# Attention with a delta rule: 16x16 blocks inverted by halves, work moved from VectorE to GpSimd and ScalarE

### What is the reference?

```python
def step(S, ch):
    Q, K, V, bt = ch
    Kb = K * bt
    Vb = V * bt
    A = jnp.eye(C, dtype=dt) + jnp.tril(jnp.einsum('bhcd,bhed->bhce', Kb, K), -1)
    T = solve_triangular(A.astype(jnp.float32), jnp.broadcast_to(I32, A.shape), lower=True).astype(dt)
    W = T @ Kb
    U = T @ Vb
    St = S.swapaxes(-1, -2)
    mid = U - W @ St
    O = Q @ St + jnp.einsum('bhcd,bhed->bhce', Q, K) * M @ mid
    S_new = S + mid.swapaxes(-1, -2) @ K
    return (S_new, O)
```

### Which lines change?

- GpSimd inverts the two 8x8 diagonal halves of every 16x16 block together, row by row (1 + 12 instructions), and gets the lower left 8x8 quarter as a product of three 8x8 matrices, twice 4 instructions (multiply, and a tree of three adds). With the turned copy that is 22 instructions for 30 before.
- VectorE no longer scales the inverse. The inverse stays unscaled in one of two buffers by turns (`inverses`), and GpSimd multiplies beta into the remainder (`remainder_scaled`).
- The off-diagonal blocks at 32 and 64 are written by ScalarE into the unscaled inverse, VectorE's two functions for it go.
- The order of calls changes in the bodies of all five engines; in the queue of SyncE the weights of the next expert layer wait for `mid_done` in place of `tc_ready`, and are asked for ahead of the residual of the last step.

The diff, without the declarations of buffers and semaphores and the order of ScalarE's calls:

```diff
@@ -957,13 +967,14 @@
         i32 = sb("i32", [P, 2, 2, P])
         x32 = sb("x32", [P, 2, 2, H * 2 * SB])
         tt = sb("tt", [P, H, P // 2])
-        tc = sb("tc", [P, 2, H, P])
+        tb = sb("tb", [P, 2, H, P])
+        inverses = (raw_w[:, 4608:5632].rearrange("p (s h t) -> p s h t", s=2, h=H), tb[:])
         state = sb("state", [P, 2, PR, P])
         mid = sb("mid", [P, 2, H, P])
...
@@ -1124,7 +1135,7 @@
                 hold(sq_ready, NS)
                 for h in range(2):
-                    hold(tc_ready[h], NS)
+                    hold(mid_done[h], NS)
                 load_experts(sp, kept.stage, fresh, w_loaded)
             def spread_blocks(g):
...
@@ -1162,13 +1173,11 @@
             def body(f, g, t, s, u, v):
                 if g:
                     spread_blocks(g)
+                    take_blocks(g)
+                if s and isinstance(s[0], int) and s[0] == NS - 1:
+                    load_weights()
                 if s:
                     load_residual(s)
-                if s and isinstance(s[0], int) and s[0] == NS - 1:
-                    load_weights()
-                if g:
-                    take_blocks(g)
-                if s:
                     store_result(s)
                 if v and v[1] == 1:
                     load_batch(v)
...
@@ -1404,11 +1414,11 @@
                 m, par, _ = st
                 for s in range(2):
                     pe.wait_ge(r_ready[s], m + 1)
-                    pe.wait_ge(tc_ready[s], m + 1)
+                    pe.wait_ge(tu_whole[s], m + 1)
                     for h in range(H):
                         r = h // 2
-                        last = pe.matmul(sc[:, s, h * P:(h + 1) * P], tc[:, s, h, :], vn[:, par, s, r * P:(r + 1) * P],
+                        last = pe.matmul(sc[:, s, h * P:(h + 1) * P], inverses[par % 2][:, s, h, :], vn[:, par, s, r * P:(r + 1) * P],
                                          start=(h == 0), stop=True, skip_group_check=True)
                     last.then_inc(mid_done[s], 1)
...
@@ -1456,45 +1466,45 @@
             def body(f, g, t, s, u, v):
+                if t and isinstance(t[0], int) and t[0] == 0:
+                    column_sums()
                 if g:
                     if isinstance(g[0], int) and g[0] == 0:
                         pe.wait_ge(masks, 1)
                         pe.wait_ge(zeroed, 1 + ZEROED)
                     gram(g, 0)
-                if s:
-                    state_in(s, v)
                 if f:
                     x_turn(f)
                 if s:
                     out_in(s)
+                    state_in(s, v)
                 if g:
                     gram(g, 1)
+                if f:
+                    qkv(f, 0)
                 if s:
                     mids(s)
-                if f:
-                    qkv(f, 0)
-                if s:
                     outputs(s)
+                if f:
+                    beta_rows(f)
                 if t:
                     first_products16(t)
                 if f:
                     qkv(f, 1)
-                if t and isinstance(t[0], int) and t[0] == 0:
-                    column_sums()
                 if s:
                     state_out(s)
                 if t:
                     second_products16(t)
                 if f:
-                    beta_rows(f)
+                    qkv(f, 2)
+                if t:
+                    first_products32(t)
+                if f:
+                    beta_turn(f)
+                if s:
+                    out_turn(s)
                 if u:
                     gate_turn(u)
-                if t:
-                    first_products32(t)
-                if s:
-                    out_turn(s)
-                if f:
-                    qkv(f, 2)
                 if t:
                     second_products32(t)
                 if s:
@@ -1503,8 +1513,6 @@
                     first_products64(t)
                 if u:
                     gate_products(u, v)
-                if f:
-                    beta_turn(f)
                 if v and v[1] == 3:
                     positions(v, u)
                 if t:
...
@@ -1620,35 +1628,6 @@
                                   tp[:, 0, :].rearrange("p (i c) -> p i c", i=4),
                                   same32[:].unsqueeze(1).broadcast_to([P, 4, P]), ALU.mult).then_inc(x32_ready, 1)
-            def second_out32(t):
-                m, par, _ = t
-                dve.wait_ge(u32_done, m + 1)
-                for j in range(2):
-                    first, second = slice(64 * j, 64 * j + 32), slice(64 * j + 32, 64 * j + 64)
-                    dve.tensor_scalar(tu[first].rearrange("p s h t -> p (s h) t")[:, :, second],
-                                      tp[first, 0, 0:2 * P].rearrange("p (g c) -> p g c", c=32), -1.0, None, ALU.mult)\
-                       .then_inc(tu_ready, 1)
-
-            def second_out64(t):
-                m, par, _ = t
-                half = slice(0, P // 2)
-                for s in range(2):
-                    dve.wait_ge(tc_part, 2 * m + s + 1)
-                    dve.wait_ge(u64_done, m + 1)
-                    dve.scalar_tensor_tensor(tc[half, s, :, P // 2:],
-                                             tp[half, s, 0:2 * P].rearrange("p (h t) -> p h t", h=H), -1.0,
-                                             cc[half, par, s, :].unsqueeze(2).broadcast_to([P // 2, H, P // 2]),
-                                             ALU.mult, ALU.mult).then_inc(tc_ready[s], 1)
-
-            def scale_inverse(t):
-                m, par, _ = t
-                for s in range(2):
-                    dve.wait_ge(tu_part, 4 * (m + 1))
-                    dve.wait_ge(tu_ready, 2 * (m + 1))
-                    wait(dve, mid_done[s], m)
-                    dve.tensor_tensor(tc[:, s], tu[:, s], cc[:, par, s, :].unsqueeze(2).broadcast_to([P, H, P]),
-                                      ALU.mult).then_inc(tc_part, 1)
-
             def remainder(st):
                 m, par, _ = st
@@ -1656,7 +1635,7 @@
                     dve.wait_ge(ks_done[s], m + 1)
                     dve.wait_ge(vn_ready, m + 1)
                     dve.tensor_tensor(vn[:, par, s, :], vn[:, par, s, :], sc[:, s, 0:DM], ALU.subtract)\
-                       .then_inc(r_ready[s], 1)
+                       .then_inc(rest_ready, 1)
             def state_add(st):
                 m = st[0]
@@ -1841,7 +1820,7 @@
                 for s in range(2):
                     dve.memset(state[:, s], 0.0).then_inc(s_ready[s], 1)
-                for buf in (mid[:], n16[:], i16[:], i32[:], tu, n32[:]):
+                for buf in (mid[:], n16[:], i16[:], i32[:], *inverses, n32[:]):
                     dve.memset(buf, 0.0).then_inc(zeroed, 1)
                 for buf in (picked, upto2, upto4, upto8):
                     dve.memset(buf[:, :, 0:GB], 0.0).then_inc(zeroed, 1)
...
@@ -1859,74 +1838,69 @@
                     gram_out(g, 0)
                 if f:
                     x_low(f)
-                    history(f)
-                    if isinstance(f[0], int) and f[0] == 0:
-                        clear_buffers()
                 if s:
                     remainder(s)
+                if f:
+                    history(f)
                 if g:
                     gram_out(g, 1)
-                if t and isinstance(t[0], int) and t[0] == 0:
-                    column_sums_out()
-                if v and v[1] == 3:
-                    gate_scores(v)
                 if v and v[1] == 2:
                     gate_second(v)
+                if more:
+                    norm_stats(after(f))
                 if v and v[1] == 1:
                     gate_norm(v)
                 if u:
                     gate_stats(u)
+                if f:
+                    conv(f, 0, 1)
+                if v and v[1] == 3:
+                    gate_scores(v)
+                if s:
+                    out_norm(s)
+                if f:
+                    conv(f, 0, 2, 3)
+                if t:
+                    first_out16(t)
+                if f:
+                    if isinstance(f[0], int) and f[0] == 0:
+                        clear_buffers()
                 if v and v[1] == 3:
                     gate_row_ends(v)
-                if v and v[1] == 1:
-                    gate_first(v)
-                if more:
-                    norm_stats(after(f))
-                if f:
-                    conv(f, 0, 1)
-                if s:
-                    out_norm(s)
-                if t:
-                    first_out16(t)
-                if f:
-                    conv(f, 0, 2, 3)
                 if s:
                     state_add(s)
                 if t:
                     second_out16(t)
-                if more:
-                    norm_in(after(f))
+                if t and isinstance(t[0], int) and t[0] == 0:
+                    column_sums_out()
+                if f:
+                    conv(f, 1, 1, 2)
```

(197 more changed lines are left out.)

11 lines of the change are left out of this document (4 added, 7 removed).

### Where does the old version spend its time?

How to read it: one execution, slowest core, us unless ns; L and a number is a source line. 1 busy time by engine, 2 the same in 40 slices (tenths; PEclk the granted TensorE clock), 3 DMA queues, 4 the chain that set the end, 5 groups by cost and what they waited for, 6 DMA issues and landing times. The chain is left out here.

```text
span 1630.8 us, 36945 instructions
## 1 busy us (share of the span) xinstructions
PE 1349.6 (83%) x11688; PEld 1254.0 (77%) x11688; DVE 1239.3 (76%) x3235; ACT 875.4 (54%) x1725; POOL 986.3 (60%) x1719
## 2 busy tenths in 40 slices
PE   6674994994579999898999999999999761995996
PEld 6673994994468888887888888888888761995896
DVE  6664772674669999999999999999999645673574
ACT  2123773771446666656566566565666412772673
POOL 4762773675346566676675866866767622475366
PEclk6656997997779999999999999999999975998898
DMA  7426976661011213122212221222222245885682
GB/s 207 154 102 189 312 250 243 219 234 51 10 30 38 58 36 78 37 77 55 70 45 75 64 75 39 75 65 58 56 74 59 68 117 150 259 273 183 247 280 91
DMA packets 224026, 195.90 MB, mean 120 GB/s; under 512 B 105556, under 2 KB 186714, under 8 KB 223840
## 3 DMA queue, kind: packets, MB, share of 16 engines
q1 hardware_dynamic: 190560, 117.21, 26.0%
q0 software_dynamic: 24576, 67.94, 11.4%
q10 hardware_dynamic: 8704, 8.39, 1.7%
HBM read 103.68 MB, written 96.10 MB: 123 GB/s over the span
## 5 line engine op out<-in xcount | busy, mean ns | idle before, releaser
L1563 DVE SCALAR_TENSOR_TENSOR raw_w<-attn_raw,taps,raw_w 128x256 f32<-128x256 f32 x576 | 252.0, 495 | 18.1 <-ACT raw_w L1971 16.4
L468 PE MATMUL ffn_both<-ws,ffn_xhi 128*128 x1152 | 203.9, 289 | 0.5
L2225 POOL TENSOR_TENSOR attn_inv<-attn_inv,attn_term 64x14 f32<-64x14 f32 (+6 forms) x448 | 148.2, 331 | 35.1
L468 PEld LDWEIGHTS ffn_both<-ws,ffn_xhi 128*128 128x128 f32 x1152 | 164.3, 192 | 2.9 <-issue 2.8
L2222 POOL TENSOR_TENSOR attn_term<-attn_small,attn_inv 64x14 f32<-64x14 f32 (+6 forms) x448 | 139.2, 311 | 35.1
L457 PE MATMUL ffn_both<-ident,ffn_xb 128*128 128x128 f32 x576 | 82.0, 290 | 92.5 <-ACT ffn_xb L752 92.5
L1202 PE MATMUL attn_fr<-attn_xhi,wqkv 128*128 128x256 f32 x768 | 149.3, 297 | 8.2 <-ACT attn_bth L1978 6.6
L457 PEld LDWEIGHTS ffn_both<-ident,ffn_xb 128*128 128x128 f32 x576 | 70.1, 150 | 94.7 <-ACT ffn_xb L752 74.3
L491 PE MATMUL ffn_yb<-ws,ffn_hhi 128*128 x576 | 119.5, 292 | 6.2 <-DVE ffn_hlo L667 6.2
L1202 PEld LDWEIGHTS attn_fr<-attn_xhi,wqkv 128*128 128x128 f32 x768 | 114.1, 195 | 9.8 <-ACT attn_bth L1978 7.2
L662 DVE TENSOR_TENSOR ffn_hid<-ffn_both,ffn_sil 128x512 f32<-128x512 f32 x72 | 49.8, 691 | 89.3 <-ACT ffn_sil L764 89.3
(11 more groups left out here) (309 smaller groups left out, 4223.3 us busy)
## 6 DMA issues: line engine op xcount, KB each, us to landing
ffn_more_rows<-second_rows SPq DMA_DIRECT2D x56, 259.0 KB
ffn_xb<-second_rows SPq DMA_DIRECT2D x48, 259.0 KB
raw_w<-second_rows SPq DMA_DIRECT2D x40, 259.0 KB
ffn_more_rows<-first_rows SPq DMA_DIRECT2D x64, 131.0 KB
ffn_xb<-in_L_attn_x_dram SPq DMA_DIRECT2D x8, 1024.0 KB, 5.8
attn_xin<-x_after_first ACTq DMA_DIRECT2D x32, 256.0 KB, 2.7
attn_xres<-x_after_first SPq DMA_DIRECT2D x32, 256.0 KB, 2.7
x_after_attention<-attn_xres SPq DMA_DIRECT2D x32, 256.0 KB, 2.2
```

The costliest lines, as they stand in the source:

```text
L468: last = pe.matmul(hp[:, j, :], (xhi, xlo)[b][:, k % 2, q, j * P:(j + 1) * P], ws[:, bass.ds(experts[j], 1), a, q].rearrange("p o d -> p ( ...
L1563: dve.scalar_tensor_tensor(acc[:, j, r], raw[:, j, r, :, tap:tap + P], taps[:, j, r, tap:tap + 1], acc[:, j, r], ALU.mult, ALU.add)\
L2225: pool.tensor_tensor(v[:, j + 1:, 0:j], v[:, j + 1:, 0:j], term[:, 0:k, 0:j], ALU.subtract)\
```

### How long did it take before?

| | |
|---|---|
| time, median of 3 runs | 1627.75 us (1623.27 to 1633.61) |
| the profiled execution, its time | 1632.55 us |
| its span | 1630.8 us, 36945 instructions |
| TensorE busy | 1349.6 us (83%) |
| VectorE busy | 1239.3 us (76%) |
| GpSimd busy | 986.3 us (60%) |
| ScalarE busy | 875.4 us (54%) |

### What did the forecast say?

VectorE, relieved to 23.4 us, would leave TensorE's 25.4 us as the bound, in a 26.6 us step: 1628 - 30 (1.1 us in about 28 steps) + 3 (later loads) = 1601 us, range 1576 to 1632.

### Did it help?

Run time went up by 2.3%.

The changed kernel takes 1667.45 us (median of 9 runs, 1659.03 to 1672.46) against 1630.28 us for the kernel before (10 runs of the same comparison): ratio 1.0231, 95% interval 1.0207 to 1.0254. It is slower by 37 us. The execution that was profiled took 1676.31 us, 9 us above that median, so its trace overstates the loss a little, by some 0.3 us a step.

What follows compares the result with a forecast made beforehand.

Steps and rivals of the forecast that it cites:

- VectorE sets the step, with TensorE close behind: Attention stage before the change: of a 27.7 us step VectorE is busy for 26.4 us, TensorE for 25.4.
- three groups leave VectorE: Attention stage: scaling the inverse, signed off-diagonal copies and the last block leave VectorE, 3.0 us a step, leaving it 23.4 us.
- forecast gain of 30 less 3: Whole kernel: 1.1 us less in about 28 full steps, 30 us, with 3 us back for the last step's later loads.
- The scaling on GpSimd: Attention stage: scaling the remainder costs GpSimd some 1.1 to 1.3 us a step, by a 128x512 product's 1043 ns.
- GpSimd stays about level and off the path: Attention stage: remainder scaling is set against replacing 9.0 us of solve by 3 and 5.5 us; VectorE then needs 23.4.
- The price of the halves on GpSimd: GpSimd's inversion: 28 solve instructions, 9.0 us, replaced by 12 short ones and 8 of the product, estimated 3 and 5.5.
- The strongest way to the other side: Attention stage: remainder's scaling queues on GpSimd, mids and state's chain start 1.5 us late every step, 1650 us; no own chance.
- 3 us lost at the end: End of the attention stage: the last step's weights and residual start later in the queue, costing 3 us.

### Why was the prediction wrong?

Predicted were 1601 us, 1.7% less than before, from 1576 to 1632. Measured were 1667.45 against 1630.28 us, ratio 1.0231. The main cause is the inversion by halves, at 64 us. It replaces short GpSimd instructions with products of 512 and sums of 256 elements per partition (1.6 and 0.77 us), and while one of them runs, VectorE's convolution and normalisation, whose operands all lie in SBUF, stand still: every convolution instruction that started during a product ended just after it. The convolution's 18 instructions per step went from 494 to 603 ns on the mean, with single ones up to 1.8 us. With the old row-by-row inversion put back in the changed kernel, and nothing else, the kernel took 1603.3 us, ratio 0.9825 to before, and the convolution 498 ns; with the halves alone put into the kernel before it took 1733.61 us, ratio 1.0614. That the halves cost the time is shown by these two kernels, and that they stall VectorE by the traces; that the stalls are most of the 64 us is argued from what follows.

- **That VectorE sets the step, with TensorE close behind: right as a reading**, and it is why stalls on VectorE can be so dear. In the kernel before it was busy for 26.1 of 27.4 us, TensorE for 25.4.
- **That three groups leave VectorE and take 3.0 us a step with them, to 23.4 us: right by itself.** With the rows' inversion put back VectorE is busy for 23.6 us, the step is 26.6 us as forecast, and the time 28 us below before, for a forecast gain of 30 less 3. TensorE is then the busiest engine, as the prediction had it, at 24.9 us. The scaling on GpSimd, priced at 1.1 to 1.3 us, took 2 times 0.61.
- **"GpSimd stays about level and off the path", and with it VectorE's 23.4 us a step: the step that failed.** It counted what the new instructions cost GpSimd and asked only whether GpSimd would be late. It put what they do to VectorE while they run at nothing. In the changed kernel VectorE was busy for 26.2 us of a step of 28.9, with the old inversion put back for 23.6 of 26.6; it was idle for 2.8 against 3.1 us, so the longer step is all VectorE's busy time. Followed through the four kinds of steps (they differ in the gate's work), the changed kernel against the same with the old inversion by rows:

```
step kind (position modulo 4)            0      1      2      3
convolution's time per step, us       +2.25  +2.90  +2.80  +0.41
length of the step, us                +2.63  +3.23  +2.09  +1.09
```

  Where the stalls are few, the step is lengthened least. Most of the 3 us that VectorE was relieved of came back as 2.1 us more convolution and, by the normalisation's 775 ns for 458, 0.6 us more there.
- **The price of the halves on GpSimd was too low as well.** I put 9.0 us against an estimated 8.5. Measured were 3.4 us for the 12 short instructions and 6.2 for the 8 of the products, together 9.5, against 8.4 us for the 28 rows' instructions in the changed kernel with the old inversion put back. With the gaps between instructions it is 11.2 against 10.7 us: fewer instructions, but not less time. And GpSimd's time isn't free: one power of 1.84 us a step, added to the kernel with rows, cost 32 us. At that rate the halves' 0.5 us a step would be some 9 of the 64 us (an estimate from these two numbers). The clock granted to TensorE, 0.95 to 0.98 for 1.00, is in the rest too and was not separated: TensorE is busy for 26.0 us of a step for 24.9 with rows. But its idle time grew as well, from 1.7 to 2.9 us, which speaks against TensorE as the bound.
- **The strongest way to the other side that I named was not what happened.** It had the mids (the matmuls of the inverse with the remainder) start 1.5 us late in every step, because the remainder's scaling queues on GpSimd. In the changed kernel that wait is 5.9 us in 500, 0.3 us a step, for 3.2 in 500 with the old inversion put back. It does come true when GpSimd is loaded more: with the products cut into 64-element pieces the stalls all but went (convolution 511 ns), that wait rose to 43.9 us in 500, and the time to 1714.7 us.
- **The new order of calls was not priced at all, and is worth much.** With the old order the changed kernel took 1727.03 us, 60 us more. The new order spreads the convolution over VectorE's step differently, so that fewer of its instructions start during a product (1.4 a step for 2.0 in the old order, 550 to 1250 us) or a first sum (1.0 for 2.0): their mean is 603 ns for 648. That is 0.8 us of the 1.7 us by which the mean step is longer; the rest, the waits that the order removes and the clock among it, was not taken apart.
- **3 us lost at the end, because the last step's weights and residual start later in the queue: not there.** From the last step's first convolution instruction to the end are 376.8 us in both kernels.

What stays open is the split of the 64 us among stalls, GpSimd's own time and the clock. It is not settled that stalls cost what they last: a product added to the kernel with rows cost only 5 us more than a power of about the same length, though it raised the convolution's mean from 502 to 545 ns, 0.8 us a step. There GpSimd held up the step first (the mids' wait for it was 15.0 and 14.1 us in 500), and the stalls fell into VectorE's idle time. In the changed kernel that wait was 5.9 us, so less of the stalls should be hidden there; that was not tried by itself.

### What carries over to other kernels?

When work is given to GpSimd, look at what VectorE runs meanwhile: a VectorE instruction with two tensor operands in SBUF (the convolution), and here also one that scales a single SBUF tensor (the normalisation), stopped for as long as GpSimd streamed its elements. One with an operand in PSUM (342 ns in either kernel) and a reduction of an SBUF tensor (1212 and 1217 ns) did not. If VectorE is the busiest engine, many short GpSimd instructions can be better than few long ones that take hardly more time in sum (8.4 against 9.5 us a step here, and 64 us of the kernel's time). And fewer instructions at more elements each must be priced by the rows of GpSimd's own instructions of that size, not by their number.

### What did the runs show of the hardware?

- A VectorE instruction of 128x256 with two SBUF inputs took 477 ns alone, and 1138 ns on the mean beside a GpSimd product of 64x512 (up to 1.8 us), 942 ns beside a sum of 64x256 and 607 ns beside one of 64x128. It grows with the elements that GpSimd streams. All 35 that started during a product ended 282 to 292 ns after it.
- Not every instruction that reads SBUF alone is held up: five reductions of 128x1024 that started during a product took 1219 ns, 1217 elsewhere. The normalisation, one SBUF tensor of 128x256 and two values per partition, was held up: some 400 ns with GpSimd idle, 775 on the mean in the changed kernel.
- It isn't the length of the GpSimd instruction: beside a power of 128x8, which took 1.8 us, it was 477 and 485 ns, beside a row scatter 480. The Trainium skill, on the page "SBUF — State Buffer", section "Who interferes with whom", has the block last for the whole instruction; here that holds for the products and sums (the 35 above), not for the power.
- GpSimd is held up in turn: with the products cut into pieces of 64 elements, the 158 pieces of the first product that met a convolution or normalisation instruction took 497 ns on the mean, the 26 that met none 346, and the second product's, which never met one, 342. Of the whole products in the changed kernel, the five with none beside them (all second products) took 1492 to 1502 ns, the 18 first products with one running at their start 1521 to 1735.
- On GpSimd 64 partitions of 64 elements took 0.32 to 0.34 us and of 512 elements 1.54 to 1.6 us, so by a straight line between them the fixed part of an instruction is 0.14 to 0.17 us (an estimate), and 8 pieces cost 2.7 to 3.8 us for 1.6.
